# Moving the heads' softmax shift from VectorE to ScalarE in a four-layer graph network

## The edit

VectorE no longer makes the shift. ScalarE makes it just before each head's exponentials, after waiting for that head's maxima, and then waits for its own result.

```diff
             def scores(h, s, n, before):          # ScalarE
+                act.wait_ge(head_top[h // 2], nth(n, 2, 1 + h % 2))
+                act.activation(shift[s][:, h, :], top[s][:, h, :], ACT.Copy, scale=-SCALE).then_inc(head_shift[h // 2], 1)
                 act.wait_ge(head_shift[h // 2], nth(n, 2, 1 + h % 2))
                 for t in range(T):
                     ex = act.activation(probs[s][:, h, t, :], probs[s][:, h, t, :], ACT.Exp,
...
-                def shifted(h):                   # VectorE
-                    dve.wait_ge(head_top[i], nth(n, 2, 1 + h % 2))
-                    dve.tensor_scalar(shift[s][:, h, :], top[s][:, h, :], -SCALE, None, ALU.mult)\
-                        .then_inc(head_shift[i], 1)
-
-                masked(2 * i, 0)
-                masked(2 * i, 1).then_inc(head_top[i], 1)
-                masked(2 * i + 1, 0)
-                shifted(2 * i)
-                masked(2 * i + 1, 1).then_inc(head_top[i], 1)
-                shifted(2 * i + 1)
+                for h in (2 * i, 2 * i + 1):
+                    masked(h, 0)
+                    masked(h, 1).then_inc(head_top[i], 1)
```

## The program it belongs to

```python
h = jnp.maximum(_layernorm(x, axis=-1), 0.0)
Q = (h @ Wq + bq).reshape(b, n, 4, 64)      # K and V likewise
scores = jnp.einsum('bnhd,bmhd->bhnm', Q, K) * scale
scores = jnp.where(mask, -jnp.inf, scores)
attn = jax.nn.softmax(scores, axis=-1)
out = jnp.einsum('bhnm,bmhd->bnhd', attn, V).reshape(b, n, 256)
out = _layernorm(out @ Wo + bo) * gamma + beta
x = x + out
```

## The kernel as it stood

| | |
|---|---|
| median of three runs | 2968.62 us (2966.26 to 2971.2) |
| profiled execution | 2968.32 us, span 2966.5 us |
| TensorE busy | 2732.6 us, 92% |
| VectorE busy | 2610.6 us, 88% |
| ScalarE busy | 2345.1 us, 79% |
| GpSimd busy | 1017.1 us, 34% |
| chain that ended last | TensorE 59%, VectorE 37%, ScalarE 2% |

### Profiler output for the unedited kernel

How to read it: one execution, slowest core, us unless ns; L and a number is a source line. 1 busy time by engine, 2 the same in 40 slices (tenths; PEclk the granted TensorE clock), 3 DMA queues, 4 the chain that set the end, 5 groups by cost and what they waited for, 6 DMA issues and landing times.

```text
span 2966.5 us, 58961 instructions
## 1 busy us (share of the span) xinstructions
PE 2732.6 (92%) x20992; PEld 2483.8 (84%) x20992; DVE 2610.6 (88%) x8308; ACT 2345.1 (79%) x6154; POOL 1017.1 (34%) x1298
## 2 busy tenths in 40 slices
PE   4899999999999999999999999999999999999986
PEld 3788888888888888888888888888888888888874
DVE  5789889889889899899899899899899899899884
ACT  3688888888888888888888888888888888888873
POOL 2333233243243233233233333333333333333332
PEclk7999999999999999999999999999999999999997
DMA  3000000000000000000000000000000000000000
GB/s 110 1 8 15 9 15 15 9 15 16 9 15 15 9 15 15 9 16 16 8 15 16 8 15 15 9 15 14 10 15 12 12 15 9 15 15 5 8 8 11
DMA packets 24596, 43.36 MB, mean 15 GB/s; under 512 B 3696, under 2 KB 6512, under 8 KB 24304
## 3 DMA queue, kind: packets, MB, share of 16 engines
q1 hardware_dynamic: 24304, 39.60, 4.1%
HBM read 22.81 MB, written 16.78 MB: 13 GB/s over the span
## 4 chain that ended last, share of the span: by engine, by line
PE 59%; DVE 37%; ACT 2%; issue 1%; POOL 0%; DMA 0%; POOLq 0%; SPq 0%; DVEq 0%
PE banks L830 13%; PE banks L824 12%; PE banks L825 11%; PE banks L842 9%; PE banks L817 8%; DVE shift L776 6%; DVE probs L769 6%; DVE probs L685 5%; PE banks L1059 4%; DVE probs L720 3%; DVE probs L741 3%; DVE norm_low L621 2%; DVE h_full_low L641 2%; DVE h_buf L762 1%; PE banks L905 1%; DVE y_out L685 1%
## 5 line engine op out<-in xcount | busy, mean ns | idle before, releaser
L842 PE MATMUL banks<-ident,probs 128*128 128x128 f32 x3072 | 474.2, 281 | 153.5 <-DVE probs L685 52.7
L842 PEld LDWEIGHTS banks<-ident,probs 128*128 128x128 f32 x3072 | 343.0, 141 | 222.1 <-issue 79.7
L389 POOL TENSOR_TENSOR var_eps<-mean_var,eps 128x2 f32<-128x2 f32 x256 | 53.3, 208 | 979.9 <-DVE mean_var L673 979.9
L817 PE MATMUL banks<-h_buf,probs_t 128*128 128x256 f32 x1536 | 378.6, 383 | 1.3 <-ACT probs_t L496 1.3
L407 POOL TENSOR_TENSOR hid_low<-hid_t,hid_high 128x512 fp32r<-128x512 f32 x128 | 164.0, 1282 | 552.5 <-ACT hid_high L466 552.5
L817 PEld LDWEIGHTS banks<-h_buf,probs_t 128*128 128x128 f32 x1536 | 274.5, 192 | 30.2 <-ACT probs_t L496 1.9
L545 ACT ACTIVATE probs<-probs,shift 128x256 f32<-128x256 f32 x512 | 254.6, 499 | 38.2 <-DVE shift L776 38.2
L824 PE MATMUL banks<-w_full_high,hid_high 128*128 128x258 f32 (+1 forms) x1024 | 268.0, 294 | 10.1 <-DVE w_full_low L591 9.7
L490 ACT ACTIVATE probs<-probs,shift 128x256 f32<-128x256 f32 x512 | 257.6, 515 | 0.4 <-DVE probs L720 0.2
L825 PE MATMUL banks<-w_full_low,hid_high 128*128 128x258 f32 (+1 forms) x1024 | 257.0, 282 | 0.0
L396 POOL TENSOR_TENSOR hid_t<-hid_t,probs 128x512 f32<-128x512 f32 x128 | 170.7, 1333 | 161.6 <-DVE probs L741 161.6
(11 more groups left out here) (168 smaller groups left out, 9589.5 us busy)
## 6 DMA issues: line engine op xcount, KB each, us to landing
out_dram<-y_out SPq DMA_DIRECT2D x64, 256.0 KB, 2.1
x_even<-in_x_dram SPq DMA_DIRECT2D x32, 256.0 KB, 2.7
x_odd<-in_x_dram SPq DMA_DIRECT2D x32, 256.0 KB, 2.7
probs_t<-in_L_gnn_mlp_w_dram SPq DMA_DIRECT2D x2, 512.0 KB, 7.5
probs<-in_L_gnn_W_fc_dram SPq DMA_DIRECT2D x1, 1024.0 KB, 9.1
y_out<-in_L_gnn_W_dram SPq DMA_DIRECT2D x2, 256.0 KB, 5.7
probs_t<-in_L_gnn_a_dram SPq DMA_DIRECT2D x2, 256.0 KB, 7.0
hid_t<-in_L_gnn_a_fc_dram SPq DMA_DIRECT2D x1, 512.0 KB, 8.9
```

The lines of the kernel that those rows point to most:

```text
L817: mm = pe.matmul(out, a, b, start=(k == 0), stop=(k == len(lhs) - 1))
L842: tr = pe.transpose(bank[:, b * 2 * P + a * P:b * 2 * P + (a + 1) * P], src[:, a, b * P:(b + 1) * P], ident[:, :])
```

## On the chip

New time over old: 0.9708, so faster.

The changed kernel took 2881.22 us (median of four runs, 2878.18 to 2883.54) against 2967.44 us for the kernel before in its four runs: ratio 0.9708, 95% interval 0.9691 to 0.9725. That is 86 us, or 1.35 us for each of 64 samples.

What follows compares the result with a forecast made beforehand. TensorE, busy 42.15 of 44.60 us, was taken as nearly the bound; recovering 0.8 and 0.7 us less ScalarE's give-back left 1.3 us per sample, 83 us of 2968.6, so 2886 us, range 2840 to 2940.

Steps and rivals of the forecast that it cites:

- The stall: VectorE's two-column shifts: 0.16 us each, or close to 1 where they overlap a GpSimd operation, then ending with it.
- The bound: Steady period of 44.60 us: TensorE busy 42.15, nearly the bound, with about 2.45 us per sample left in waits.
- The forecast of 1.3 us a sample and 2886 us: Whole kernel: TensorE recovers 1.0 to 1.6 us per sample, likeliest 1.3; over 64 samples 83 us of 2968.6.
- which waits TensorE gets back: TensorE's waits behind VectorE's shifts: 0.8 us at a head pair's last mask and 0.7 at hid_low, both recovered.
- what ScalarE gives back: Four small ScalarE activations before the heads' transposes, 0.3 us each, 1.2 per sample, partly absorbed by existing waits.
- the slower end that the prediction named: ScalarE's shift with round trip costs 0.8 us, 3.2 a sample on a serial path: about 2994 us; chance of slower 0.08.

## Looking back

### Why the prediction came close, and which of its steps failed

**The main cause.** A shift on VectorE, two columns read from SBUF, waited until the GpSimd operation beside it had ended: 763 ns on the mean over all of them, where it took at most 171 ns once three GpSimd operations were cut from 512 columns to 4. Moving it to ScalarE took 86 us off the kernel, 2967.44 to 2881.22. With those GpSimd operations cut, the same move made the kernel slower, 2806.5 to 2853.54 us. So the gain comes from the wait for GpSimd, and not from having less to do on VectorE.

**Where the 1.43 us of a period came from.** hid_low is what the rounded hid_high leaves of hid_t; GpSimd makes its first half, VectorE its second. From the start of GpSimd's hid_low to TensorE's product with VectorE's hid_low it took 7.29 us before (1532.96 to 1540.25) and 5.84 after (1488.93 to 1494.77). Of these 1.45 us, 0.69 are an idle time of GpSimd: the first stalled shift kept back VectorE's elu (line 741), which GpSimd's next sum needs; over the span that wait of GpSimd's fell from 161.6 to 118.1 us. The other 0.7 lie between the end of GpSimd's last operation and that product: 1.43 us before (1538.82 to 1540.25) and 0.70 after (1494.07 to 1494.77). There VectorE's x update (0.67 us from its start to hid_low's) came after the last stalled shift and stood ahead of hid_low, and it is now done while GpSimd still works. With the shifts of heads 0 and 1 alone on ScalarE the kernel took 2924.59 us, half of the gain, and the stretch took 6.56 us (1509.03 to 1515.59), 1.43 of them behind GpSimd's last operation: the first part without the second.

**What was right.** The stall was read from the trace as such: the shift ended within 0.03 us of GpSimd's operation while the masks beside it kept their 0.41 us. The bound, TensorE with some 2.45 us of waits in a period of 44.60, held. The forecast of 1.3 us a sample and 2886 us was met with 1.35 us and 2881 us, though in part by luck, as its misses below offset each other. The Trainium skill, SBUF — State Buffer, section "SBUF: two separate sides", states that VectorE and GpSimd share one pair of SBUF ports, that a VectorE operation in a two-port mode holds it for the whole instruction, as a GpSimd operation does, and that the one that comes second blocks fully. The trace agrees: 0.93 us for a shift that takes 0.16 alone, and ends that fall together.

**The step that failed: which waits TensorE gets back.** The prediction said that TensorE would recover the 0.8 us that it waited for the masks and the 0.7 us for hid_low. The first came back whole (47.9 us over the span fell to 1.0). Of the second only half did: 43.0 fell to 21.2 us. Part of the stall moved. hid_low, with two inputs in SBUF, now meets GpSimd's last operation itself and takes 1.58 us in place of 0.68. Of the shifts' 195.2 us of busy time VectorE lost only 120.3, and the largest rise was that of hid_low's group, by 54.5 (88.7 to 143.2). The Trainium skill, SBUF — State Buffer, section "Who interferes with whom", states that an instruction with two SBUF inputs contends with a GpSimd instruction that reads SBUF. hid_low's 1.58 us agree. The sum still came out since TensorE's busy time also fell, by 0.27 us a period (42.15 to 41.88), which the prediction had not counted. Most of that came with the wait for the masks: before, it broke the eight transposes of two heads in two, 0.60 and 0.63 us; after, they ran in a row in 1.04. Over the span TensorE's waits fell by 68 us and its busy time by 22.

**The step that failed: what ScalarE gives back.** The prediction took 0.3 us for each shift on ScalarE, 1.2 a sample, and set part of it against the gain. Measured were 0.22 to 0.23 us from a shift to its exponential, some 0.9 a sample, and none of it reached the end: with no shift on any engine the kernel took 2878.87 us. GpSimd's four operations in a row, 5.14 us (1488.93 to 1494.07), with hid_low behind them, are the longer path. The cost is real where that path is short: with GpSimd's operations cut, ScalarE's shifts made the kernel 47 us slower. So the slower end that the prediction named, by a ScalarE path that takes more than the stall, appeared only in the kernel without the stall.

**What it left out.** The prediction saw VectorE wait for GpSimd, but not that GpSimd then waited for VectorE: half of the gain lies there. An experiment of mine missed for the like reason. A spare operation put back on VectorE, reading SBUF, was to cost 50 us or more and cost nothing (2880.85 us), because its stall, 0.60 us in one period, lay inside the one that hid_low had anyway: hid_low's group took 106.6 us there in place of 143.2.

### What to carry to other kernels

A small VectorE operation that takes many times its least duration, and ends when a GpSimd operation ends, is waiting and not working. The profile counts this as busy time, so compare its minimum with its mean: here 155 ns against 763. Before moving it, ask which later operation of VectorE meets GpSimd's operations, since the stall can pass to that one, as it did to hid_low, and whether GpSimd itself waits for something behind the stalled operation. Such a move pays for the stall: here it gained 86 us with GpSimd busy beside it and lost 47 us with GpSimd's long operations cut.

### What was not expected of the hardware

A TENSOR_SCALAR of two columns that reads SBUF took up to 886 ns beside GpSimd's operations, while the same operation reading PSUM never took over 157 ns, both writing SBUF. So an operation of 0.16 us can carry a wait of several times its own work. The Trainium skill, VectorE: DVE Perf Modes, section "Mode 2×_2P — use both read ports for one tensor", states that a tensor_scalar in SBUF, in fp32 too, can take both of VectorE's read ports and that a PSUM source cannot. The two maxima agree with it.
